# Setup counts tile ends instead of edges, layer 3's attention loop is issued in another order, and ScalarE scales a scalar part in layer 1

## The chip, the cores and the metric

The kernel runs on one core of one Trainium2 chip. The metric is the device time of one execution in microseconds (us). The core has five engines that run their own instruction queues and meet at semaphores: TensorE (PE, matmuls, with PEld for its weight loads), VectorE (DVE), ScalarE (ACT), GpSimd (POOL, which here also issues every gather by index), and SyncE (SP, which issues the plain transfers). The profile is of one execution.

## The reference, cut to what matters

A graph network of four layers over 12,500 nodes with 160 features (64 scalars and 32 vectors of 3) and 200,000 edges sorted by destination:

```python
h = relu(layernorm(x)); x = x + L0(h, ...)   # messages summed over dst
h = relu(layernorm(x)); x = x + L1(h, ...)   # attention over the edges of each node, 4 heads
h = relu(layernorm(x)); x = x + L2(h, ...)   # messages summed over dst
h = relu(layernorm(x)); x = x + L3(h, ...)   # attention, 8 heads, then a feed-forward part
```

Each edge of layers 1 and 3 gathers a row of its source and one of its destination and adds them (`ms`, `mv`), multiplies them with weights made from edge features (layer 3: a small network with two normalisations, `h = silu(_ln(edge_scalars @ rw1 + rb1))`, twice, then `@ rw3`), forms scalar, dot and cross products with the edge's own vector, applies linear maps, and gets attention logits `a`. A softmax over the edges of a destination weights the values, which are then summed:

```python
ns = segment_sum(vs * a[..., None], edge_dst)
nv = segment_sum(vv * a[..., None, None], edge_dst)
```

Layer 1 has a second round of products and maps on the gated values: `out_s = w_ss * s * y0`, with `s = silu`-gated scalars and `y0` the edge's scalar attribute.

## The kernel before

Edges are padded to 200,704 = 1568 tiles of 128 (`T`); four tiles (`G`) make a block, so an edge loop has 392 rounds (`S`). Nodes are 98 tiles of 128 (`NT`). The program is a chain of phases, each its own block of five engine programs with a barrier between: `setup`; then for each layer `node_phase` (normalise, make the tables that edges gather from), an edge phase (`edge_conv` in layers 0 and 2, `edge_attention` in 1 and 3) and `carry_phase` (a scan over tiles); then a last `node_phase`. In the profiled execution layer 1's edge loop lies between about 3400 and 8910 us and layer 3's between about 12,400 and 18,260 us.

**Sums by destination.** Edges are sorted by `dst`, so an edge tile leaves running sums per edge, and a node reads two rows: the one of its last edge (`e.last`) and, if its edges began in an earlier tile, the carry of that tile (`e.carry`). `setup` works these row numbers out. For each of the 200,704 edges it makes a one-hot of `dst % 128` (`is_lo`) and one of `dst // 128` (`is_hi`), in 392 rounds of four columns, and PE sums their products into `counts` (nodes as 128 x 98, by 1568 matmuls). A triangle matmul and a scan make running sums, and some fifteen dependent DVE instructions on 128 x 98 turn them into `e.last` and `e.carry`. `setup` also loads everything that stays in SBUF (`loaded`, nine transfers), stores `pens` (resets for the softmax scans) and writes single rows of zeros.

**Order of work.** `rounds(engine, stages, total)` issues in every iteration i the stages of its list in that order; a stage with lag l works on round i - l. So each engine's queue is the list, over and over, and an engine waits wherever an instruction at its queue's head is not ready. Layer 3's stages:

- PE: `weights` (edge weights), `ex` (turns the exponents `arg` and the shift `shb`), `turn` (turns the products x1, x2, x3 into `ring`; the third turn waits for ACT's copy of the first, as both use one bank), `maps_al` (logit inputs), `zt` and `z` (the small network: turn, and two 64-column matmul groups), `maps_at` (logits; needs DVE's `bends`), `maps_sv` (value maps, needs `joint` of the round before), `sums` (sum within the tile).
- ACT: `exps` (exp of `arg`), `wrap` (copies 64 columns of `m`), `spread` (copies what `ex` turned), `turn`, `bends` (tanh), `silu`, `squares`, `joint` (copies sums to `out`), `same_dst` (four squares and a relu, for a matrix of equal destinations).
- DVE: `scaled` (zn = ps_n * rs, needs POOL's rs), `product_a` (three products of `m`; the second needs `wrap`), `joint` (values times attention), `bends`, `product_b` (eight products and sums), `hidden`, `variance`, `add_rows` (source row + destination row = `m`), `shifts` (two scans and `arg`).
- POOL: eight gathers by index a round (`fetch`), then `power` (rs = ve to the power -1/2), which needs `variance`. Both are in a plain list.

Layer 1's loop is of the same kind. Its DVE stage `second` holds, among 13 instructions, `z1 = z23 * y0` on 128 x 256, where `z23[:, :, 0:64]` comes from ACT's stage `halves` as tanh/2 + 1/2. POOL adds the rows there.

**Layer 0's node phase** has 98 rounds: DVE `stats` (three instructions), POOL `rs` and `nb` (rs to the power -1/2, shift), ACT `hidden` and copies, PE turns and table maps, DVE `store_tables`.

## Time and profile before

| | us |
|---|---|
| median of 3 executions | 18921.55 (18896.64 to 18934.07) |
| profiled execution, its own time | 18927.58 |
| its span | 18925.9 |
| PE busy | 15308.6 (81%) |
| DVE busy | 15149.4 (80%) |
| POOL busy | 12776.9 (68%) |
| ACT busy | 10265.7 (54%) |

The busy share is an average over phases with different limits, so each edited phase has to be read by itself. A row of the timeline gives start, duration, engine, line, the instruction and, in brackets, how long its engine sat idle before it and what ended the wait. A windows row gives the stretch, its length, the busy time and count of PE, PEld, DVE, ACT and POOL, PEclk, the DMA engines' busy share and GB/s. PEclk is the clock granted to TensorE, as a share of 2.4 GHz: 1.00 is 2.4 and 0.50 is 1.2 GHz.

### The profile page before, as it was taken

The numbers are of one execution on the slowest core, as the hardware profiler recorded it, in microseconds if no ns is written. First come the engines' busy times: TensorE is split into PE (matmuls) and PEld (weight loads), VectorE is DVE, ScalarE is ACT, GpSimd is POOL, SyncE is SP. The second block draws the span as 40 slices with busy tenths as digits, with TensorE's granted clock in tenths as the row PEclk, the third lists the DMA queues.
The fourth block names the chain that finished last, engine by engine and source line by source line (L and its number), as shares of the span: only waits on it lengthen the run. The fifth ranks groups of instructions, "written<-read, shape, count | busy, mean of one in ns | idle before, by whom it ended". The sixth has DMA issues, their size and how long they took to land. (4 is left out here: it accounts for less than half of the span.)

```text
span 18925.9 us, 407357 instructions
## 1 busy us (share of the span) xinstructions
PE 15308.6 (81%) x94843; PEld 12310.7 (65%) x94843; DVE 15149.4 (80%) x37017; ACT 10265.7 (54%) x26963; POOL 12776.9 (68%) x11958
## 2 busy tenths in 40 slices
PE   4899987899999999998655655768888888888867
PEld 2555555688888888887455555456766676667655
DVE  9688874799999999998677777477777777777767
ACT  0444444566776676665355555445555555555545
POOL 0577766777777777775577777556666667666645
PEclk9899998999999999999577777889999989999988
DMA  0599983433333333333378888333333333333323
GB/s 36 149 264 262 263 242 104 91 98 98 98 98 97 98 98 98 97 98 78 70 217 239 240 242 238 87 91 100 97 100 100 99 97 101 100 100 98 100 73 61
DMA packets 2142800, 2421.92 MB, mean 128 GB/s; under 512 B 311506, under 2 KB 1680567, under 8 KB 2142199
## 3 DMA queue, kind: packets, MB, share of 16 engines
q1 hardware_dynamic: 1622006, 1379.54, 23.7%
q0 software_dynamic: 520576, 1040.31, 23.1%
q14 instruction: 182, 1.48, 0.0%
q8 instruction: 36, 0.59, 0.0%
HBM read 1623.88 MB, written 794.75 MB: 128 GB/s over the span
## 5 line engine op out<-in xcount | busy, mean ns | idle before, releaser
L644 POOL DMA_INDIRECT edge_row<-table_src,setup_src_cols x3136 | 3424.8, 1092 | 955.5 <-issue 857.7
L1076 POOL DMA_INDIRECT edge_row<-table_src,setup_src_cols x3136 | 3175.1, 1012 | 1180.0 <-issue 868.1
L1076 POOL DMA_INDIRECT edge_row<-table_dst,setup_dst_cols x3136 | 3198.2, 1020 | 955.6 <-issue 955.0
L691 PE MATMUL edge_ps_a<-edge_msg,edge_same 128*128 128x384 f32 (+1 forms) x6272 | 1978.3, 445 | 1076.4 <-DVE edge_msg L814 758.0
L691 PEld LDWEIGHTS edge_ps_a<-edge_msg,edge_same 128*128 128x128 f32 x6272 | 1191.9, 222 | 1718.3 <-issue 1012.9
L720 ACT COPY edge_out<-edge_ps_a 128x384 f32<-128x384 f32 (+1 forms) x2352 | 1050.2, 462 | 930.9 <-PE edge_ps_a L691 924.9
L1091 POOL TENSOR_TENSOR edge_rs<-edge_ve,setup_minus_half 128x8 f32<-128x8 f32 (+1 forms) x394 | 897.5, 2278 | 956.9 <-DVE edge_ve L1495 956.6
L1366 ACT COPY edge_out<-edge_ring 128x328 f32<-128x328 f32 (+1 forms) x1568 | 677.7, 432 | 1518.8 <-PE edge_ring L1223 1444.3
L1234 PE MATMUL edge_ps_v<-edge_w_v,edge_x2t 128*128 128x64 f32 x6272 | 1318.4, 295 | 23.1 <-DVE edge_msg L1591 10.0
L1235 PE MATMUL edge_ps_v<-edge_w_v,edge_x3t 128*128 128x64 f32 x6272 | 1318.2, 295 | 0.0
L1223 PE MATMUL edge_ring<-edge_msg,edge_same 128*128 128x164 f32 (+1 forms) x6272 | 1279.5, 342 | 26.7 <-DVE edge_msg L1591 5.7
L1127 PE MATMUL edge_ring<-setup_ident,edge_x 128*128 128x128 f32 x6272 | 968.2, 277 | 313.6 <-ACT edge_x1t L1314 313.5
L1223 PEld LDWEIGHTS edge_ring<-edge_msg,edge_same 128*128 128x128 f32 x6272 | 1018.9, 209 | 138.1 <-ACT edge_z3t L1314 117.9
L1234 PEld LDWEIGHTS edge_ps_v<-edge_w_v,edge_x2t 128*128 128x128 f32 x6272 | 1054.3, 211 | 46.3 <-DVE edge_msg L1591 37.3
L1235 PEld LDWEIGHTS edge_ps_v<-edge_w_v,edge_x3t 128*128 128x128 f32 x6272 | 1055.2, 211 | 0.0
L1127 PEld LDWEIGHTS edge_ring<-setup_ident,edge_x 128*128 128x128 f32 x6272 | 699.1, 142 | 477.3 <-issue 477.3
L1536 DVE TENSOR_TENSOR edge_t<-edge_m,setup_ea_cols 128x384 f32<-128x384 f32 x784 | 440.2, 562 | 686.2 <-ACT edge_m L1319 686.2
L797 DVE TENSOR_TENSOR edge_u<-edge_row,setup_ea_cols 128x1024 f32<-128x1024 f32 x392 | 480.9, 1227 | 546.1 <-DMA edge_row<-table_src,setup_src_cols 527.5
L1086 POOL TENSOR_TENSOR edge_m<-edge_row 128x640 f32<-128x640 f32 x392 | 740.9, 1890 | 231.0 <-issue 211.1
L711 ACT ACTIVATE edge_sig<-edge_ps_w 128x640 f32<-128x640 f32 x392 | 275.6, 703 | 1044.4 <-PE edge_ps_w L676 841.3
L1242 PE MATMUL edge_ps_l<-edge_x1t,edge_w_al 128*128 128x512 f32 (+1 forms) x1568 | 834.2, 614 | 5.3 <-DVE edge_arg L1641 4.4
L676 PE MATMUL edge_ps_w<-edge_w_rad,edge_feat 128*128 128x160 f32 x3136 | 712.5, 390 | 13.4 <-DMA edge_feat<-in_ea_rows 13.4
(402 smaller groups left out, 45922.8 us busy)
## 6 DMA issues: line engine op xcount, KB each, us to landing
edge_dst_b<-in_dst_rows SPq DMA_DIRECT2D x1568, 256.0 KB, 4.9
edge_rows<-edge_out SPq DMA_DIRECT2D x784, 384.0 KB
edge_rows<-edge_out SPq DMA_DIRECT2D x392, 352.0 KB
edge_rows<-edge_out SPq DMA_DIRECT2D x392, 336.0 KB, 4.2
edge_rows<-edge_out SPq DMA_DIRECT2D x392, 320.0 KB, 3.9
edge_row<-table_src,setup_src_cols POOLq DMA_INDIRECT x6272, 4.8
edge_feat<-in_ea_rows SPq DMA_DIRECT2D x392, 130.0 KB
edge_pen<-resets SPq DMA_DIRECT2D x3136, 16.1 KB
```

Source lines behind the costliest of these rows:

```text
L644: pool.indirect_dma_start(row[:, p, g, :], None, e.tsrc[layer], bass.IndirectOffsetOnAxis(ap=e.src[:, t:t + 1], axis=0))\
L676: mm = nc.tensor.matmul(ps_w[:, b, g, 0:(192 if L0 else W)], lhs, w_b[:, :] if L0 else w_a[:, :], start=True, stop=True)
L691: mm = nc.tensor.matmul(ps_a[:, bank, 0:MW], same[:, b, g], msg[:, b, g], start=True, stop=True)
L720: nc.scalar.copy(out[:, b, per * u:per * u + per], ps_a[:, at[0]:at[-1] + 1, 0:MW])\
L1076: pool.indirect_dma_start(row[:, b, k, g, :], None, table, bass.IndirectOffsetOnAxis(ap=cols[:, t:t + 1], axis=0))\
L1086: nc.gpsimd.tensor_tensor(m[:, b, :, 0:W], row[:, b, 0], row[:, b, 1], ALU.add).then_inc(KM.sem, 1)
L1091: nc.gpsimd.tensor_tensor(rs[:, k0:k1, :].rearrange("p k g -> p (k g)"), ve[:, k0:k1, :].rearrange("p k g -> p (k g)"), e.mhalf[:, 0:G * ( ...
L1127: t = tp(ring[i][:, g * P:(g + 1) * P], a2[:, g, P * (k - 1):P * k], e.ident[:, :])
L1223: t = mm(bank[:, 256 * g:256 * g + MW], same[:, b, 2 * k + g], msg[:, b, 2 * k + g], start=True, stop=True)
L1234: mm(ps_v[:, g, 0:64], xt[:, g * P:(g + 1) * P], wv[:, 0, :], start=True, stop=True)
L1235: t = mm(ps_v[:, g, 64:128], yt[:, g * P:(g + 1) * P], wv[:, 1, :], start=True, stop=True)
L1242: mm(ps_l[0:P if L1 else C0, :], w_al[:, :], x1t[:, :], start=True, stop=True).then_inc(PM.sem, 1)
```

## The change

It has three parts.

1. **Setup.** One-hots are made of the last destination of every tile only: 1568 values, laid out as 112 x 14, in one pair of DVE instructions and 14 matmuls. Their running sum is, for each node, the tile that its last edge lies in (`tile_of`, put into `e.carry`). How many edges of that tile are at or below the node is found in layer 0's node phase: POOL gathers for each of the 98 node tiles the 128 destinations of each node's tile (`fetch_tile`), DVE compares and counts (`count_upto`, two instructions on 128 x 128), and behind the loop PE shifts the result by one node (`up`, `corner`) and a chain of 15 DVE instructions makes `e.last` and `e.carry`.
2. **Layer 1.** The DVE instruction for `z1[:, :, 0:64]` goes. ACT makes it behind `halves`, from `sh` (the tanh): y0 * sh + y0, four instructions of 128 x 64, and the weights `w_s2` behind it are halved. PE's `turn2` waits for it (`AM`, "zy").
3. **Layer 3.** The lists of PE, ACT and DVE stand in another order. `wrap` and `add_rows` both work one round further ahead of the products than the order within an iteration made them do before.

```diff
@@ setup
-            rounds(dve, [(hots, 0)], S)
-            dve.wait_ge(counted, S)
+            tt(is_lo[:, :, :], iota[0:TP, :].unsqueeze(1).to_broadcast([TP, TQ, P]),
+               lo[:, :].unsqueeze(2).to_broadcast([TP, TQ, P]), ALU.is_equal).then_inc(hot, 1)
+            tt(is_hi[:, :, :], iota[0:TP, 0:NT].unsqueeze(1).to_broadcast([TP, TQ, NT]),
+               hi[:, :].unsqueeze(2).to_broadcast([TP, TQ, NT]), ALU.is_equal).then_inc(hot, 1)
+            dve.wait_ge(loaded, 9 * 16)
...
@@ tensor
-            rounds(pe, [(count, 1)], S)
+            for q in range(TQ):
+                mm = nc.tensor.matmul(counts[:, 0:NT], is_lo[:, q], is_hi[:, q], start=q == 0, stop=q == TQ - 1)
...
@@ node_phase, gpsimd
+            def fetch_tile(r):
+                p, k = r % RB, r // RB
+                if k:
+                    wait(pool, NC_, r - RB, "upto")
+                    pool.wait_ge(rows_in[p], 16 * k)
+                    pool.nop(nofuse=True)
+                pool.indirect_dma_start(trow[:, p, :], None, d["dst_rows"].rearrange("a (t f) -> (a t) f", f=P),
+                                        bass.IndirectOffsetOnAxis(ap=e.carry[:, r:r + 1], axis=0)).then_inc(rows_in[p], 16)
+
             for i in range(-1, NT + lag_h):
                 r = i - lag_x
+                if layer == 0 and i + 1 < NT:
+                    fetch_tile(i + 1)
...
@@ node_phase, vector
+            def count_upto(r, p, k):
...
+                done(tt(upto[:, b, :], trow[:, p, :], node_id[:, bass.ds(r, 1)].to_broadcast([P, P]), ALU.is_le))
+                wait(dve, NC_, r, "upto")
+                dve.nop(nofuse=True)
+                done(nc.vector.tensor_reduce(both[:, 1, bass.ds(r, 1)], upto[:, b, :], AX.X, ALU.add))
...
-                   ([(stats, lag_x)] if opens else []), NT, RB)
+                   ([(stats, lag_x)] if opens else []) + ([(count_upto, 3)] if layer == 0 else []), NT, RB)
...
@@ edge_attention, layer 1: tensor, scalar, vector
             def turn2(r, b, n):
                 wait(pe, VM, r, "o0b")
+                wait(pe, AM, r, "zy")
...
+                for g in range(G):
+                    y0 = y0s[:, bass.ds(r * G + g, 1)]
+                    ins = af(z1[:, g, 0:C0], sh[:, g, 0:C0], ACT.Identity, scale=y0, bias=y0)
+                ins.then_inc(AM.sem, 1)
...
-                wait(dve, AM, r, "z")
-                done(tt(z1[:, :, 0:C0], z23[:, :, 0:C0], y0.to_broadcast([P, G, C0]), ALU.mult))
...
@@ edge_attention, layer 3: tensor, scalar, vector
-                   [(weights, LW), (ex, LE), (turn, LT), (maps_al, LT), (zt, 1), (maps_at, LT),
-                    (z, 0), (maps_sv, LT), (sums, LJ)], S, extra=((zt, z), 2) if not L1 else ((), 0))
+                   [(weights, LW), (ex, LE), (turn, LT), (maps_al, LT), (zt, 1), (z, 0),
+                    (maps_at, LT), (maps_sv, LT), (sums, LJ)], S, extra=((zt, z), 2) if not L1 else ((), 0))
...
-                   [(exps, LE), (wrap, LP), (spread, LJ), (turn, LT), (bends, LT), (silu, 1), (squares, 0),
-                    (joint, LJ), (same_dst, LJ - 1)], S, extra=((silu, squares), 2) if not L1 else ((), 0))
+                   [(exps, LE), (spread, LJ), (turn, LT), (bends, LT), (silu, 1), (squares, 0),
+                    (same_dst, LJ - 1), (wrap, LP - 1), (joint, LJ)], S, extra=((silu, squares), 2) if not L1 else ((), 0))
...
-                   [(scaled, 1), (product_a, LP), (joint, LJ), (bends, LT), (product_b, LP),
-                    (hidden, 1), (variance, 0), (add_rows, LP - 1), (shifts, LT)], S,
+                   [(scaled, 1), (add_rows, LP - 1), (product_a, LP), (product_b, LP), (joint, LJ), (bends, LT),
+                    (hidden, 1), (variance, 0), (shifts, LT)], S,
```

In layer 3's round PE's queue read so before, from the logit inputs (`edge_al`) on; `edge_ps_l<-edge_bend` is `maps_at`, `edge_ps_n` is `z`:

```order
L1242 MATMUL edge_ps_l<-edge_x1t,edge_w_al 64x512
L1158 MATMUL edge_ring<-setup_ident,edge_zn 128x128 x4
L1262 MATMUL edge_ps_l<-edge_bend,edge_w_ad 32x128 x4
L1142 MATMUL edge_ps_n<-edge_w,edge_feat 128x64 x4
L1142 MATMUL edge_ps_n<-edge_w,edge_h1t 128x64 x4
L1229 MATMUL edge_ps_s<-edge_w_s,edge_x1t 128x64 x4
```

And now, with the line numbers of the changed kernel:

```order
L1205 MATMUL edge_ps_l<-edge_x1t,edge_w_al 64x512
L1120 MATMUL edge_ring<-setup_ident,edge_zn 128x128 x4
L1104 MATMUL edge_ps_n<-edge_w,edge_feat 128x64 x4
L1104 MATMUL edge_ps_n<-edge_w,edge_h1t 128x64 x4
L1225 MATMUL edge_ps_l<-edge_bend,edge_w_ad 32x128 x4
L1192 MATMUL edge_ps_s<-edge_w_s,edge_x1t 128x64 x4
```

The instruction that needs DVE's `bends` has moved behind the eight matmuls of `z`.

DVE's queue in layer 3 around the end of one iteration and the start of the next, before (`edge_ve` is `variance`, `edge_zn` is `scaled`, `edge_m<-edge_row` is `add_rows`, `edge_msg` is `joint`):

```order
L1495 TENSOR_SCALAR edge_ve<-edge_ve 128x8
L1523 TENSOR_TENSOR edge_m<-edge_row 128x4x160
L1634 SCALAR_TENSOR_TENSOR edge_shf<-edge_pen,edge_ps_l 128x128
L1638 SCALAR_TENSOR_TENSOR edge_shb<-edge_pen,edge_shf 128x128
L1641 TENSOR_TENSOR edge_arg<-edge_ps_l,edge_shb 128x128
L1502 TENSOR_TENSOR edge_zn<-edge_ps_n,edge_rs 128x2x4x64
L1534 TENSOR_TENSOR edge_dot<-edge_m,setup_ea_cols 128x384
L1536 TENSOR_TENSOR edge_t<-edge_m,setup_ea_cols 128x384
L1539 TENSOR_TENSOR edge_t<-edge_m,setup_ea_cols 128x384
L1585 TENSOR_TENSOR edge_msg<-edge_ps_s,edge_msg 128x4x64
```

And now:

```order
L1465 TENSOR_SCALAR edge_ve<-edge_ve 128x8
L1602 SCALAR_TENSOR_TENSOR edge_shf<-edge_pen,edge_ps_l 128x128
L1606 SCALAR_TENSOR_TENSOR edge_shb<-edge_pen,edge_shf 128x128
L1609 TENSOR_TENSOR edge_arg<-edge_ps_l,edge_shb 128x128
L1472 TENSOR_TENSOR edge_zn<-edge_ps_n,edge_rs 128x2x4x64
L1493 TENSOR_TENSOR edge_m<-edge_row 128x4x160
L1504 TENSOR_TENSOR edge_dot<-edge_m,setup_ea_cols 128x384
L1506 TENSOR_TENSOR edge_t<-edge_m,setup_ea_cols 128x384
L1509 TENSOR_TENSOR edge_t<-edge_m,setup_ea_cols 128x384
L1521 TENSOR_TENSOR edge_x<-edge_m,edge_ps_w 128x4x64
```

`add_rows` no longer stands between `variance` and `scaled`, and `product_b` (`edge_x`) follows `product_a`, ahead of `joint`.

ACT's queue in layer 3 at the same seam, before (`edge_out` is `joint`, `edge_same` `same_dst`, `edge_arg` `exps`, `edge_m` `wrap`):

```order
L1291 ACTIVATE edge_sq<-edge_ps_n 128x512
L1366 COPY edge_out<-edge_ring 128x2x168 x2
L1355 ACTIVATE edge_same<-edge_dst_b,setup_ea_cols 128x128 x4
L1359 ACTIVATE edge_same<-edge_same 128x512
L88 UNCONDITIONAL_BRANCH
L88 ISA
L1333 ACTIVATE edge_arg<-edge_arg 128x128
```

And now:

```order
L1254 ACTIVATE edge_sq<-edge_ps_n 128x512
L1320 ACTIVATE edge_same<-edge_dst_b,setup_ea_cols 128x128 x4
L1324 ACTIVATE edge_same<-edge_same 128x512
L1284 COPY edge_m<-edge_m 128x4x64
L1331 COPY edge_out<-edge_ring 128x2x168 x2
L88 UNCONDITIONAL_BRANCH
L88 ISA
L1298 ACTIVATE edge_arg<-edge_arg 128x128
```

`same_dst` and `wrap` now stand ahead of the copies of the sums, and the exponents directly behind these.

## Rows read from the trace of the kernel before

**Rows 1.** Windows: 13 quick rounds, 6 long ones, layer 3's loop, layer 1's.

```profile
14472.70:14653.10 180.40, 146.31 (x1094) 121.04 (x1093) 150.68 (x325) 102.74 (x248) 130.20 (x115) 1.00 0.38 105
13516.20:13620.00 103.80, 90.37 (x506) 78.39 (x505) 69.64 (x150) 47.41 (x114) 63.24 (x58) 0.77 0.34 88
12462.80:18257.80 5795.00, 4817.06 (x32758) 4039.81 (x32757) 4517.03 (x9748) 3084.12 (x7420) 3947.49 (x3492) 0.92 0.37 99
3471.40:8907.60 5436.20, 5091.13 (x39032) 4409.70 (x39031) 5095.46 (x11700) 3800.12 (x10145) 3973.08 (x3479) 1.00 0.37 97
```

**Rows 2.** Timeline of setup and of the first instruction behind it.

```profile
42.90 0.98 DVE L244 TENSOR_SCALAR setup_hi_i<-setup_dst_cols 128x1568 int32<-128x1568 int32 x1 [42.90 <-DMA setup_node_attr<-in_attr]
46.63 1.78 DVE L250 TENSOR_TENSOR setup_chain<-setup_ends 128x1568 f32<-128x1568 int32 x1
51.77 0.63 DVE L263 TENSOR_TENSOR setup_is_lo<-setup_iota,setup_lo 128x512 bf16<-128x512 f32 x1
...
55.94 0.55 SPq L219 DMA_DIRECT2D carry_rows<-setup_crow  x2
...
475.36 0.26 DVE L272 COPY setup_cnt<-counts 128x98 f32<-128x98 f32 x1 [0.60 <-PE counts L317]
...
483.20 0.40 POOL L1933 MEMSET node_w_open<- 128x256 f32 x2 [481.00 <-POOLq L106]
```

**Rows 3.** Timeline of POOL in two rounds of layer 0's node phase.

```profile
601.85 0.55 POOL L1952 TENSOR_TENSOR node_rs<-node_mv,setup_minus_half 128x1 f32<-128x1 f32 x1 [1.17 <-DVE node_mv L2336]
604.00 0.55 POOL L1952 TENSOR_TENSOR node_rs<-node_mv,setup_minus_half 128x1 f32<-128x1 f32 x1 [1.25 <-DVE node_mv L2336]
```

**Rows 4.** Waits, 4000 to 8500 us of layer 1: total, times, longest.

```profile
PE edge_ring L1127 <- ACT edge_x1t L1314: 129.9, 323, 0.5
PE edge_ps_v L1234 <- DVE edge_msg L1591: 7.2, 18, 0.5
...
DVE edge_msg L1585 <- ACT edge_out L1346: 112.7, 184, 1.3
```

**Rows 5.** Timeline of ACT in one round of layer 1.

```profile
6018.58 1.03 ACT L1376 ACTIVATE edge_wy<-edge_ps_w,setup_ea_cols 128x96 f32<-128x96 f32 x4
6020.88 0.17 ACT L1343 COPY edge_msg<-edge_ps_s 128x16 f32<-128x16 f32 x1 [1.27 <-PE edge_ps_s L1204]
```

**Rows 6.** Timeline of PE in a quick round of layer 3.

```profile
14514.23 0.30 PE L1203 MATMUL edge_ps_s<-setup_ident,edge_arg 128*128 128x128 f32 x1 [1.25 <-ACT edge_arg L1333]
...
14519.25 0.42 PE L1262 MATMUL edge_ps_l<-edge_bend,edge_w_ad 128*32 128x128 f32 x8 [1.03 <-DVE edge_bend L1596]
```

**Rows 7.** Timeline of DVE in the same round.

```profile
14512.51 0.69 DVE L1502 TENSOR_TENSOR edge_zn<-edge_ps_n,edge_rs 128x512 f32<-128x512 f32 x1 [0.42 <-POOL edge_rs L1091]
...
14514.42 0.56 DVE L1536 TENSOR_TENSOR edge_t<-edge_m,setup_ea_cols 128x384 f32<-128x384 f32 x1 [0.75 <-ACT edge_m L1319]
...
14518.42 0.68 DVE L1596 SCALAR_TENSOR_TENSOR edge_bend<-edge_bend,edge_ps_l 64x512 f32<-64x512 f32 x1 [0.73 <-ACT edge_bend L1387]
...
14523.87 0.17 DVE L1495 TENSOR_SCALAR edge_ve<-edge_ve 128x8 f32<-128x8 f32 x1
14524.06 0.83 DVE L1523 TENSOR_TENSOR edge_m<-edge_row 128x640 f32<-128x640 f32 x1
...
14526.45 0.69 DVE L1502 TENSOR_TENSOR edge_zn<-edge_ps_n,edge_rs 128x512 f32<-128x512 f32 x1 [0.32 <-POOL edge_rs L1091]
```

**Rows 8.** Timeline of POOL there: the last of eight gathers, and the power.

```profile
14521.60 0.95 POOL L1076 DMA_INDIRECT edge_row<-table_dst,setup_dst_cols  x1 [0.30 <-issue]
14524.12 2.29 POOL L1091 TENSOR_TENSOR edge_rs<-edge_ve,setup_minus_half 128x8 f32<-128x8 f32 x1 [1.57 <-DVE edge_ve L1495]
```

**Rows 9.** Windows in one long round: `maps_at` and `z`, then the next four stages.

```profile
13538.10:13540.70 2.60, 2.60 (x28) 2.40 (x29) 2.60 (x9) 0.92 (x2) 0.10 (x1) 1.00 0.15 39
13540.70:13547.50 6.80, 6.80 (x31) 6.80 (x31) 5.18 (x10) 0.83 (x2) 4.05 (x3) 0.50 0.08 18
```

**Rows 10.** The page's part 5: POOL's addition of rows in layer 1.

```profile
L1086 POOL TENSOR_TENSOR edge_m<-edge_row 128x640 f32<-128x640 f32 x392 | 740.9, 1890 | 231.0 <-issue 211.1
```

More of the change, by code:

```diff
@@ L303, in _ @@
[L303 to L308 removed]
+            nc.vector.tensor_copy(e.carry[:, :], tile_of[:, :]).then_inc(vec, 1)
@@ L310, in _ @@
         @block.tensor
         def _(pe):
-            def count(r, b, n):
-                pe.wait_ge(hot, 2 * r + 2)
-                for g in range(G):
-                    first = isinstance(r, int) and r == 0 and g == 0
-                    final = isinstance(r, int) and r == S - 1 and g == G - 1
-                    mm = nc.tensor.matmul(counts[:, 0:NT], is_lo[:, b, g], is_hi[:, b, g],
-                                          start=first, stop=final)
-                mm.then_inc(counted, 1)
@@ L1318, in wrap @@
                 wait(act, KM, r, "m")
+                if not early(r):
+                    wait(act, VP, r - 2, "vs")
                 copy(m[:, b, :, W:W + 64], m[:, b, :, 64:128]).then_inc(AW.sem, 1)
@@ L1744, in node_phase @@
             ps_g = ps("ps_g", [P, 512])
+        if layer == 0:
+            trow = tmp("tile_row", [P, RB, P], I32)
+            upto = tmp("upto", [P, 2, P])
+            both = tmp("tile_and_count", [P, 2, NT])
+            prv = tmp("previous", [P, 2, NT])
+            node_id = tmp("node_id", [P, NT])
+            up = tmp("up", [P, P])
+            corner = tmp("corner", [P, P])
+            end, beg, has, w0, w1, til = (tmp(n, [P, NT]) for n in ("end", "beg", "has", "w0", "w1", "til"))
+            til_i = tmp("til_i", [P, NT], I32)
+            ps_p = ps("ps_previous", [P, 512])
+            rows_in = [e.pool_dma_sem(tag + f"tile_row_in{b}") for b in range(RB)]
+            masks = sem("masks")
+            NC_ = Steps(sem("vec_counts"), ["upto", "cnt"])
+            turned, fin = sem("pe_previous"), sem("vec_last_rows")
         if opens:
@@ L2085, in _ @@
                    ([(warm, 0)] if join and inner else []), NT, RB)
+            if layer == 0:
+                pe.wait_ge(masks, 5)
+                pe.wait_ge(fin, 1)
+                wait(pe, NC_, NT - 1, "cnt")
+                ps_b = ps_p[:, 0:2 * NT].rearrange("p (a n) -> p a n", a=2)
+                mm(ps_b, up[:, :], both[:, :, :], start=True, stop=False)
+                mm(ps_b[:, :, 1:NT], corner[:, :], both[:, :, 0:NT - 1], start=False, stop=True).then_inc(turned, 1)
         @block.scalar
```

125 lines of the change are left out of this document (68 added, 57 removed).

## Prediction

> **What bounds the kernel now.** I read the page first for the phases, then windows over each loop, then the waits, then a round of each edited phase row by row. Four places are touched, and each has its own limit.
>
> Setup: the timeline shows the last load landing at 42.90, a DVE chain from 46.63 to 51.77, then the one-hots; the counts are copied at 475.36 and the node phase starts at 483.20 [rows 2]. So 424 us are 392 rounds of one-hots, about 1.08 us each, and DVE is the bound: nothing else works there.
>
> Layer 0's node phase: a round takes 604.00 - 601.85 = 2.15 us, and POOL sits idle for 1.17 to 1.25 of it, waiting for DVE [rows 3]. The round is a loop of dependencies through the engines, and none of them is full.
>
> Layer 1: 5436.2 us over 391 rounds are 13.90 a round; PE is busy for 5091.13 of them, 94%, at a granted clock of 1.00, and DVE for 5095.46, 13.03 a round [rows 1]. PE's waits are mostly for ring copies by ACT (129.9 us over 323 rounds for the first turn, 0.40 a round); it waits for DVE's `joint` only 7.2 us in 323 rounds [rows 4]. PE is the bound, with DVE close behind.
>
> Layer 3: 5795.00 over 391 rounds are 14.82 a round, at a mean clock of 0.92 [rows 1]. That mean hides two kinds of rounds. Thirteen quick ones in a row took 180.40, 13.88 each, at 1.00; six long ones took 103.80, 17.30 each, at 0.77 [rows 1]. (14.82 - 13.88) / 3.42 makes 27% throttled rounds. In a quick round PE works 146.31 / 13 = 11.25 us [rows 1], and its idle time of 2.63 has two large pieces: 1.25 at `ex` for ACT's exponents and 1.03 at `maps_at` for DVE's bends [rows 6]. DVE in the same round waits 0.42 for POOL's rs, 0.75 for ACT's `wrap`, 0.18 for the copied sums and 0.73 for ACT's tanh [rows 7]. No engine is full in a quick round: it is a loop with hand-overs. In a throttled round the clock is at 1.00 through `maps_at` and `z`, PE having been idle before them, and at 0.50 for the 6.80 us of the next stages [rows 9]. At full speed these 6.80 would be 3.40, which is the whole 3.42 by which a throttled round is longer.
>
> **Setup.** The 424 us go. What stays: loads to 42.90, those DVE instructions of the chain that make pens and zeros, and the stores on SP's queue, whose last is issued at 55.94 and takes 0.55 [rows 2]. The new pair of one-hots has 14 x 128 and 14 x 98 columns; at 0.63 us for 512 columns [rows 2] these are 2.2 and 1.7 us, and they need only `dst`, so they lie under the load of the features. With 14 matmuls and the scan they end before SP's last store. I put the end of setup at 56 against 483.20: -427. The bounds are -400 (the pair of one-hots is slow by its broadcast of f32 and the stores wait for it) and -440 (setup ends with the loads).
>
> **Layer 0's node phase.** POOL gets one gather in each of 98 rounds. A gather is 0.95 of work with 0.30 of issue, seen in layer 3 [rows 8]: 1.25, about as long as POOL's idle time of 1.17 to 1.25 [rows 3]. It is issued ahead of the round's `rs`, so if it starts late it pushes `rs`. DVE gets two instructions of 128 columns, of which 512 columns take 0.69 [rows 7]: about 0.5 together. Bounds: nothing, if both fall in idle time, and 98 x 1.25 = +123, if the whole gather stands in the loop. I take 0.5 a round, +50, since the gather fits its gap but DVE's half microsecond is in the loop. Behind the loop the chain which today is the tail of setup, 475.36 to 483.20 or 7.84 us [rows 2], is run again, with one matmul more: +8.
>
> **Layer 1.** DVE loses an instruction of 0.42. ACT gets four of 128x64. The nearest row is four of 128x96 in 1.03 us [rows 5], so 0.9 or 1.0; ACT has an idle gap of 1.27 in the round's second half [rows 5], which covers it. If the cover is gone, 0.3 a round arrive late at `turn2`, +118. PE is the bound, so DVE's gain counts only where PE waits for DVE: 7.2 / 323 = 0.02 a round at least [rows 4], 0.42 at most if DVE were the bound all along. DVE's 13.03 and its 112.7 / 323 = 0.35 of waiting for copies [rows 1, 4] leave it 0.5 of slack in 13.90, so I stay near the lower end: 0.1 a round, -39.
>
> **Layer 3.** What the new order does, by queue. On DVE `add_rows` (0.83 [rows 7]) leaves the stretch between `variance` and `scaled`, where POOL's power stands: 2.29, from 14524.12 to 14526.41 [rows 8], and the next `scaled` starts at 14526.45 [rows 7]. It now fills DVE's time behind `scaled`. `wrap` is one round earlier, so the 0.75 falls away. `product_b` stands between `product_a` and `joint`, so the wait of 0.18 for the sums is covered, and the tanh has been ready for long when `bends` comes: the 0.73 falls away too. From `scaled` (14512.51) to the end of `variance` (14524.04) it takes 11.53 now [rows 7]; less 0.75, 0.18 and 0.73, less about 0.25 of overlap between neighbours that a wait had cut, with 0.83 for `add_rows` added, this is 10.65 at most; counting starts to starts I get 10.48 and use that. Then comes POOL: `variance` ends at 14524.04 and the next `scaled` could start at 14526.45 [rows 7]. That is 2.41, in other rounds up to 2.46, taken as 2.45, of which `shifts` fills 1.2 and DVE waits for the rest. Together 12.93, against 13.88. This is a closed loop of DVE and POOL, and PE with 11.25 of work is no longer in it: it idles for 1.68 in a quick round. On PE `z` now stands ahead of `maps_at`, so a late `bends` does not hold `z` and with it `squares`, `variance` and the power. On ACT the exponents stand directly behind the copies of the sums, no longer behind `same_dst`, which shortens the 1.25 at `ex`. POOL's last gather ends at 14522.55, 1.57 before the next power [rows 8]; the new round is 0.95 shorter, so POOL is nearly full as well, with some 0.4 to 0.6 to spare.
>
> Now the clock. A throttled round costs PE 3.42 more; with 1.68 of idle to eat, the loop gets 1.74 longer: 14.67. With the present 27% of throttled rounds the mean is 12.93 + 0.27 x 1.74 = 13.40. With all rounds throttled it is 14.67, still below 14.82. PE's idle time changes from three pieces to fewer and longer ones, near `maps_at`, just where the clock falls now [rows 9], so I take a somewhat larger share, 38%: 13.6. Worth 392 x (14.82 - 13.6) = -478. Bounds: 12.93 (-741) and 14.67 (-59).
>
> The rows say that the clock falls behind a stretch with an idle PE and small matmuls. The Trainium skill, "TensorE: Matmul & The Clock Gate", section "What's actually happening", says that the throttled state is the default and that activity releases it. By that rule a PE with 11.25 us of the same work in a shorter round is denser, and the clock should fall less often: the sum by it would use 12.93, by the row 13.6. The trace agrees with the rule as far as layer 1 goes, 94% busy at 1.00 [rows 1].
>
> The sum: -427 + 50 + 8 - 39 - 478 = -886. The profiled execution took 18927.58 and would take 18042; the median lies 6 us below it, so 18,035, rounded to 18,030.
>
> **The rivals.**
>
> A, the clock no longer falls. For it: PE is denser, 11.25 of 12.93 or 87% against 81% of a quick round now, and layer 1 at 94% keeps 1.00 [rows 1]. Against it: PE's remaining idle time comes together in one piece. Then layer 3 is at 12.93, -741, and the time is 18,921 - 408 - 741 = 17,770.
>
> B, the order buys less, as POOL becomes the bound. POOL is busy 3947.49 / 391 = 10.10 in layer 3, so a gather there takes (10.10 - 2.29) / 8 = 0.98; in layer 1, where DVE hardly rests, POOL's 3973.08 / 391 = 10.16 [rows 1] with an addition of 1.89 [rows 10] leave 1.03 a gather. With a gather of 1.03 and 0.30 between them POOL needs 2.29 + 0.2 + 8 x 1.33 = 13.1, which is more than 12.93, and then every gather that DVE holds up counts. Between this and the 14.67 of the low clock in every round, near the upper one, I put 14.3: 392 x 0.52 = -204, and 18,310. Against it: the DVE loop keeps a wait of 1.2 in which POOL is undisturbed. The Trainium skill, "SBUF — State Buffer", section "Who interferes with whom", has GpSimd's descriptor writing untouched by such DVE instructions with two inputs, which speaks against this rival; layer 1's longer gathers are the measured hint to the contrary.
>
> C, ACT comes late in layer 1. PE's waits for ring copies are its largest there [rows 4], and the new instructions stand between ACT's others. At 0.3 a round instead of -0.1 it is 157 us more: 18,190.
>
> D, slower: with one long idle piece of PE ahead of `maps_at` the clock falls in every round and stays at 0.50 for more than one stretch, so that each costs 3.42 over the quick round's 13.88 as today. Then 17.30 x 392 against 14.82 x 392 is +972, and the whole 18,921 - 408 + 972 = 19,485. It decides the sign from a mean round of 14.82 + 408 / 392 = 15.86 on. Against it: 14.67 is what one fall a round costs by my loop; it would need two.
>
> That the change does nothing is excluded for setup, whose 424 us have no cover.
>
> **How the numbers follow.** Likeliest, layer 3 at 13.3 to 13.9: 0.50, 17,910 to 18,150. A 0.15, B 0.20, C 0.10, D 0.05. The range has A and B within it and what node phase and setup add: 17,740 to 18,380; C lies inside, D outside. About 0.2%, 38 us, is what a measurement of this kernel can tell from no change. Faster by more than that: 0.94. Within it: 0.01. Slower: D, 0.05.
>
> **What would show it.** Setup: the node phase begins near 56; a start above 85 means that the new one-hots are not covered. Node phase: rounds of 2.65, POOL's idle time gone. Layer 1: rounds of 13.8 at clock 1.00, and no row of PE at `turn2` waiting for ACT. Layer 3: DVE has one wait left, for rs, near 1.2; the waits for `wrap`, the sums and the tanh are gone; PE's wait at `ex` is small; quick rounds of 12.9; and throttled ones of 14.7, in three or four of ten. Quick rounds of 13.5 with POOL's power no longer waiting for DVE would be rival B; a mean clock of 1.00 in layer 3 is A, one below 0.8 is D. What would make the prediction wrong above all is the share of throttled rounds, since each tenth of it is 0.17 us a round, 68 us in all, and the quick round's length, where 0.1 is 39 us.

## The result, and the profile after

The changed kernel takes 19347.8 us (median of 3 runs, 19322.69 to 19349.79) against 18921.55: a ratio of 1.0223, with a 95% interval of 1.0200 to 1.0247. The change makes the kernel 426 us slower; the forecast was 18,030, which is 891 us faster. The profiled execution took 19322.69 us, its span is 19321.0.

| from, to | before, us | after, us | difference | forecast |
|---|---|---|---|---|
| start to layer 0's node phase | 483.20 | 55.74 | -427.5 | -427 |
| that phase with the moved chain | 215.1 | 262.7 | +47.6 | +58 |
| from there to layer 1's first round | 2761.8 | 2734.2 | -27.6 | 0 |
| layer 1, 391 rounds | 5440.9 | 5447.0 | +6 | -39 |
| layer 3, 391 rounds | 5792.6 | 6592.7 | +800 | -478 |
| all else | 4232.4 | 4228.7 | -4 | 0 |

The rows are from the two profiled executions (395 us apart, the medians 426); an attention loop is counted from its first backward scan (`edge_shb`) on DVE to its last.

The timeline of setup after the change (columns as before the change):

```profile
3.17 2.02 DVE L248 TENSOR_TENSOR setup_is_lo<-setup_iota,setup_lo 112x1792 bf16<-112x1792 f32 x1
5.11 1.58 DVE L250 TENSOR_TENSOR setup_is_hi<-setup_iota,setup_hi 112x1372 bf16<-112x1372 f32 x1
...
51.29 0.21 DVE L276 CAST setup_carry_row<-setup_tile_of 128x98 int32<-128x98 f32 x1
55.74 0.40 POOL L1916 MEMSET node_w_open<- 128x256 f32 x2 [53.54 <-POOLq L106]
```

The pair of one-hots lies at 3 to 7 us, under the load, and the node phase begins at 55.74 in place of 483.20 [rows 2].

POOL in layer 0's node phase:

```profile
99.80 1.03 POOL L1971 DMA_INDIRECT node_tile_row<-in_dst_rows,setup_carry_row  x1 [0.46 <-issue]
100.86 0.58 POOL L1935 TENSOR_TENSOR node_rs<-node_mv,setup_minus_half 128x1 f32<-128x1 f32 x1
...
103.33 0.58 POOL L1935 TENSOR_TENSOR node_rs<-node_mv,setup_minus_half 128x1 f32<-128x1 f32 x1
```

A round is 103.33 - 100.86 = 2.47 us, and POOL's wait of 1.17 to 1.25 for DVE is gone: in nearly every round it waits for no other engine any more. The 2.15 of [rows 3] was one of the longer rounds of before. From the first `rs` to the last (491.42 to 687.78 before, 64.32 to 302.49 now) the mean is 2.02 before and 2.46 now. The granted clock of the whole phase is 0.54 now and was 0.73; with POOL waiting for nobody, that does not set these rounds.

The windows of layer 3's loop and of layer 1's, then three stretches within layer 3's loop, the second and third from one round (stretch, length, busy time and count of PE, PEld, DVE, ACT, POOL, then PEclk, the DMA share and GB/s):

```profile
12051.85:18644.51 6592.66, 5572.05 (x32751) 4908.04 (x32751) 4429.73 (x9748) 3081.57 (x7418) 3756.19 (x3493) 0.80 0.33 87
3052.60:8499.60 5447.00, 5109.97 (x39065) 4423.16 (x39066) 5099.99 (x11324) 4277.00 (x11711) 3948.09 (x3488) 1.00 0.37 97
```

```profile
14501.50:14504.40 2.90, 2.90 (x11) 2.72 (x11) 0.66 (x2) 0.74 (x3) 2.29 (x3) 0.55 0.57 156
14504.60:14514.40 9.80, 7.27 (x60) 5.77 (x59) 7.42 (x17) 6.84 (x16) 3.78 (x4) 1.00 0.31 90
14514.40:14521.40 7.00, 7.00 (x27) 6.75 (x27) 3.96 (x8) 1.17 (x3) 5.82 (x5) 0.52 0.42 105
```

Layer 3's rounds are 6592.66 / 391 = 16.86 us, against 14.82 [rows 1], at a mean clock of 0.80 against 0.92. The clock now falls to its lower level (1.2 GHz) about once in every round: the records of the granted clock have 390 falls in 391 rounds, and 116 before. As a rule it falls behind `z` and the idle time that follows, while PE is in `maps_sv` (367 of the 390), and comes back within `weights` (353).

DVE in one round of layer 3:

```profile
14499.34 0.69 DVE L1472 TENSOR_TENSOR edge_zn<-edge_ps_n,edge_rs 128x512 f32<-128x512 f32 x1 [0.49 <-POOL edge_rs L1053]
...
14501.61 0.55 DVE L1509 TENSOR_TENSOR edge_t<-edge_m,setup_ea_cols 128x384 f32<-128x384 f32 x1
14506.81 0.42 DVE L1521 TENSOR_TENSOR edge_x<-edge_m,edge_ps_w 128x256 f32<-128x256 f32 x1 [4.65 <-PE edge_ring L1089]
...
14511.48 0.67 DVE L1566 SCALAR_TENSOR_TENSOR edge_bend<-edge_bend,edge_ps_l 64x512 f32<-64x512 f32 x1
...
14514.23 0.17 DVE L1465 TENSOR_SCALAR edge_ve<-edge_ve 128x8 f32<-128x8 f32 x1
```

PE in the same round:

```profile
14502.03 2.70 PE L1133 MATMUL edge_ps_w<-edge_w_rad,edge_h2t 128*128 128x224 f32 x8
...
14506.15 0.63 PE L1089 MATMUL edge_ring<-setup_ident,edge_x 128*128 128x128 f32 x4 [0.33 <-ACT edge_x1t L1277]
...
14509.04 1.06 PE L1104 MATMUL edge_ps_n<-edge_w,edge_h1t 128*128 128x64 f32 x8
14512.30 0.42 PE L1225 MATMUL edge_ps_l<-edge_bend,edge_w_ad 128*32 128x128 f32 x8 [2.21 <-DVE edge_bend L1566]
```

DVE's waits for `wrap`, the sums and the tanh [rows 7] are gone, as forecast. But a new one of 4.65 us stands at the first instruction of `product_b` (L1521), for PE's third turn. PE in its turn waits 2.21 us at `maps_at` for `bends`, where it waited 1.03 [rows 6]. The two waits are links of one ring. `product_b` writes x1 and x23, which exist once. It begins with two waits (cut to layer 3's lines):

```python
if not L1:
    wait(dve, PW, r, "w")
if not early(r, 1):
    wait(dve, PX, r - 1, "x3")
```

The first is for PE's weights of the same edges, the second for PE to have turned the x of the round before. In the old list `product_b` stood behind `bends`, and both waits were met by then. DVE's and PE's rows of before, in the round of [rows 6, 7], show it: the third turn ends at 14516.63, and the first instruction of `product_b` begins 2.4 us later, with no idle time ahead of it:

```profile
14519.02 0.40 DVE L1551 TENSOR_TENSOR edge_x<-edge_m,edge_ps_w 128x256 f32<-128x256 f32 x1
```

```profile
14516.00 0.63 PE L1127 MATMUL edge_ring<-setup_ident,edge_x 128*128 128x128 f32 x4 [0.48 <-ACT edge_x1t L1314]
```

In the new list `joint` and `bends` stand behind it. So the round is now: third turn (PE, ends 14506.78), `product_b`, `joint` and `bends` (DVE, 14506.81 to 14512.15), then `maps_at`, `maps_sv`, `sums`, `weights`, `ex` and the turns (PE) until the next third turn ends. Nothing of this overlaps, and POOL waits near 5 us a round for `variance`.

### The profile page after: what moved, and what is told of

Its sections match the earlier page's. It is cut to its first block and busy times, and to the rows that moved or that the text cites. A ratio compares the mean times of both kernels' runs of the same rounds, so it can differ in the third digit from the quotient of the medians.

```text
span 19321.0 us, 405710 instructions
## 1 busy us (share of the span) xinstructions
PE 15886.4 (82%) x93293; PEld 13096.2 (68%) x93293; DVE 14694.4 (76%) x36045; ACT 10749.5 (56%) x28531; POOL 12621.5 (65%) x12061
## 5 line engine op out<-in xcount | busy, mean ns | idle before, releaser
L1053 POOL TENSOR_TENSOR edge_rs<-edge_ve,setup_minus_half 128x8 f32<-128x8 f32 (+1 forms) x394 | 652.8, 1657 | 1946.3 <-DVE edge_ve L1465 1946.2
L1186 PE MATMUL edge_ring<-edge_msg,edge_same 128*128 128x164 f32 (+1 forms) x6272 | 1619.9, 410 | 26.8 <-DVE edge_msg L1561 6.0
L1521 DVE TENSOR_TENSOR edge_x<-edge_m,edge_ps_w 128x256 f32<-128x256 f32 x392 | 164.9, 421 | 1818.8 <-PE edge_ring L1089 1818.8
L1198 PE MATMUL edge_ps_v<-edge_w_v,edge_x3t 128*128 128x64 f32 x6272 | 1529.5, 335 | 0.0
L1197 PE MATMUL edge_ps_v<-edge_w_v,edge_x2t 128*128 128x64 f32 x6272 | 1505.1, 330 | 19.2 <-DVE edge_msg L1561 2.6
L1186 PEld LDWEIGHTS edge_ring<-edge_msg,edge_same 128*128 128x128 f32 x6272 | 1322.5, 262 | 138.4 <-ACT edge_z3t L1277 117.8
L1198 PEld LDWEIGHTS edge_ps_v<-edge_w_v,edge_x3t 128*128 128x128 f32 x6272 | 1255.8, 248 | 0.0
L1197 PEld LDWEIGHTS edge_ps_v<-edge_w_v,edge_x2t 128*128 128x128 f32 x6272 | 1219.2, 241 | 52.7 <-DVE edge_msg L1561 48.8
L1225 PE MATMUL edge_ps_l<-edge_bend,edge_w_ad 128*32 128x128 f32 x6272 | 339.2, 287 | 863.6 <-DVE edge_bend L1566 863.6
L1133 PE MATMUL edge_ps_w<-edge_w_rad,edge_h2t 128*128 128x224 f32 x3136 | 964.8, 471 | 3.1 <-DVE edge_h2t L1485 3.1
L1133 PEld LDWEIGHTS edge_ps_w<-edge_w_rad,edge_h2t 128*128 128x128 f32 x3136 | 870.5, 285 | 56.1 <-DVE edge_h2t L1485 3.3
```

Of the source, the lines that this page charges most:

```text
L1053: nc.gpsimd.tensor_tensor(rs[:, k0:k1, :].rearrange("p k g -> p (k g)"), ve[:, k0:k1, :].rearrange("p k g -> p (k g)"), e.mhalf[:, 0:G * ( ...
L1133: t = mm(ps_w[:, g, 0:224], lhs, w_rad[:, :], start=True, stop=True)
L1186: t = mm(bank[:, 256 * g:256 * g + MW], same[:, b, 2 * k + g], msg[:, b, 2 * k + g], start=True, stop=True)
L1197: mm(ps_v[:, g, 0:64], xt[:, g * P:(g + 1) * P], wv[:, 0, :], start=True, stop=True)
L1198: t = mm(ps_v[:, g, 64:128], yt[:, g * P:(g + 1) * P], wv[:, 1, :], start=True, stop=True)
```

## The experiments

All ratios are to the kernel before on the same chip (medians 18896 to 18910 us there). Numbers of rounds are of 391 in layer 3, from the trace.

Two explanations are put against each other. Theory T is the ring: `product_b` holds `joint` and `bends` back until PE's third turn, PE's `maps_at` waits for these, and the idle time lets the clock fall. Rival C of the experiments (not rival C of the prediction, which is about layer 1) is that `z` ahead of `maps_at` makes the clock fall, whatever DVE does.

### Where the loss is

Layer 3's three lists as before, the rest changed.

```diff
-                   [(scaled, 1), (add_rows, LP - 1), (product_a, LP), (product_b, LP), (joint, LJ), (bends, LT),
-                    (hidden, 1), (variance, 0), (shifts, LT)], S,
+                   [(scaled, 1), (product_a, LP), (joint, LJ), (bends, LT), (product_b, LP),
+                    (hidden, 1), (variance, 0), (add_rows, LP - 1), (shifts, LT)], S,
```

(and PE's and ACT's lists likewise)

> The changed kernel with layer 3's three lists as they were before; setup and layer 1 stay changed. Both theories put the whole loss into layer 3: in the two traces setup and layer 0's node phase give 407 us, layer 1 takes 6, layer 3's loop takes 800. So 18,921 - 405 = about 18,515, with layer 3's rounds at 14.8 us. A time above 18,700 would mean that the loss came from somewhere else.

Measured: 18510.7 us (18490.43 to 18527.49), ratio 0.9781 (0.9761 to 0.9802); layer 3's rounds 14.90. Setup with the counting in the node phase and layer 1's part are worth 399 us together, and the new lists as a whole cost 19,348 - 18,511 = 837.

### `product_b` behind `bends`

```diff
-                   [(scaled, 1), (add_rows, LP - 1), (product_a, LP), (product_b, LP), (joint, LJ), (bends, LT),
+                   [(scaled, 1), (add_rows, LP - 1), (product_a, LP), (joint, LJ), (bends, LT), (product_b, LP),
```

> The changed kernel, and in DVE's list of layer 3 product_b alone is put back behind bends. Theory T (a serial loop: product_b now stands ahead of joint and bends, and it waits for PE's weights and for PE's third turn, so that PE's maps_at gets its bends only after turn, product_b, joint and bends in a row, and PE's clock falls as a consequence): the wait of 4.65 us at product_b goes, PE's wait of 2.21 us at maps_at too, and the mean round is 13.0 to 14.0 us, 17,830 to 18,220 in all. Rival C (the clock falls because z stands ahead of maps_at, whatever DVE does): a clock near 0.80 and a fall in every round, rounds of at least 14.7, 18,500 or more.

Measured: 17571.79 us (17561.36 to 17579.44), ratio 0.9289 (0.9270 to 0.9307). One entry of DVE's list is worth 1776 us against the changed kernel. The windows of layer 3 and of layer 1 in this run:

```profile
12030.30:16889.50 4859.20, 4470.77 (x32732) 3657.78 (x32730) 4493.52 (x9749) 3105.52 (x7418) 3867.31 (x3494) 1.00 0.43 118
3061.30:8470.30 5409.00, 5087.94 (x39069) 4418.21 (x39070) 5029.34 (x11325) 4278.34 (x11714) 4002.29 (x3488) 1.00 0.37 98
```

DVE and PE in a round, DVE first:

```profile
14501.43 0.67 DVE L1566 SCALAR_TENSOR_TENSOR edge_bend<-edge_bend,edge_ps_l 64x512 f32<-64x512 f32 x1
14502.03 0.41 DVE L1521 TENSOR_TENSOR edge_x<-edge_m,edge_ps_w 128x256 f32<-128x256 f32 x1
...
14509.03 0.69 DVE L1472 TENSOR_TENSOR edge_zn<-edge_ps_n,edge_rs 128x512 f32<-128x512 f32 x1 [0.55 <-POOL edge_rs L1053]
```

```profile
14501.26 1.06 PE L1104 MATMUL edge_ps_n<-edge_w,edge_h1t 128*128 128x64 f32 x8
14502.25 0.43 PE L1225 MATMUL edge_ps_l<-edge_bend,edge_w_ad 128*32 128x128 f32 x8
```

Both waits are gone, the round is 4859.20 / 391 = 12.43 us, and the clock falls 4 times in the whole loop. `z` still stands ahead of `maps_at`, so rival C is refuted. The round is shorter than theory T's 13.0 to 14.0; a part of this is POOL's power, on which there are experiments below.

### Two buffers for x

```diff
-        x1 = tmp("x1", [P, G, 96])
-        x23 = tmp("x23", [P, G, 256])
+        x1 = tmp("x1", [P, NX, G, 96])          # NX = 2 in layer 3
+        x23 = tmp("x23", [P, NX, G, 256])
...
-                if not early(r, 1):
-                    wait(dve, PX, r - 1, "x3")
+                if not early(r, NX):
+                    wait(dve, PX, r - NX, "x3")
```

> The changed kernel with x1 and x23 (what product_b writes and PE turns) double in layer 3, and product_b waiting for the third turn of the round before the last. No list is changed. Theory T: of the two things that product_b waits for, the later one (the third turn, which starts 1.6 us after the weights end and ends 2.2 us after them) is gone, the weights remain; the round gets at most 2.2 us shorter, 14.6 where the clock still falls each time, 18,470 in all; down to 13.0 if the clock also stays up. Rival C: rounds of 16.8 and 19,350 as before, since nothing of PE's order is changed.

Measured: 18038.93 us (18022.59 to 18047.42), ratio 0.9537 (0.9518 to 0.9556). With all three lists untouched, one wait less is worth 1309 us. What remains is the wait for the weights, in every second round, as DVE's timeline shows:

```profile
14501.84 0.42 DVE L1523 TENSOR_TENSOR edge_x<-edge_m,edge_ps_w 128x256 f32<-128x256 f32 x1 [2.21 <-PE edge_ps_w L1134]
```

The mean round is 13.64, more than 2.2 us shorter. The expectation took one kind of round; there are two. The clock falls 194 times in 391 rounds; a quarter of the rounds or more take 12.08 us, and another quarter 15.22. So the bound of 14.6 was too high because only every second round pays for the clock.

### PE's list as before

```diff
-                   [(weights, LW), (ex, LE), (turn, LT), (maps_al, LT), (zt, 1), (z, 0),
-                    (maps_at, LT), (maps_sv, LT), (sums, LJ)]
+                   [(weights, LW), (ex, LE), (turn, LT), (maps_al, LT), (zt, 1), (maps_at, LT),
+                    (z, 0), (maps_sv, LT), (sums, LJ)]
```

> The changed kernel with PE's list of layer 3 as before (maps_at ahead of z), DVE's and ACT's lists changed. Theory T: maps_at waits for bends as long as ever, and z's 1.9 us now stand behind it in the same serial loop; rounds of 17 to 18.8 us, 19,430 to 20,100 in all. Rival C: the clock no longer falls in every round and the mean is back at 14.8 or less, 18,520 or less.

Measured: 20704.18 us (20698.92 to 20710.49), ratio 1.0943 (1.0922 to 1.0964); rounds of 20.44 at a clock of 0.73.

```profile
14512.10 0.43 PE L1225 MATMUL edge_ps_l<-edge_bend,edge_w_ad 128*32 128x128 f32 x8 [3.92 <-DVE edge_bend L1566]
```

PE waits 3.92 us ahead of `maps_at` in place of 2.21, and `z` is a link of the ring. The direction is theory T's and against rival C; the size is 600 us beyond the upper end. `z`'s 1.9 are part of 3.6 more a round; the clock, lower for longer (0.73 against 0.80), would account for the rest; this is read from the clock's records (it stays low for 10.2 us or more in all rounds, against mostly 6.8) and not shown by a run of its own. So the new place of `z` was good for the changed kernel, by 1356 us.

### Filling PE's idle time

```diff
             def maps_at(r, b, n):
+                for _ in range(0 if L1 else 2):
+                    mm(ps_l[C0:2 * C0, P:SB], w_al[:, :], x1t[:, P:SB], start=True, stop=True)
```

> The changed kernel, its lists as they are, and two matmuls without a use (64 x 384 each, into a part of the logits' bank that nothing reads) in PE's queue ahead of layer 3's maps_at, where PE now idles for 2.21 us. Theory T': the serial loop of 16.8 us is 13.4 at full clock and 3.4 of low clock, and the low clock is a consequence of the idle PE. So the clock stays at 1.00, rounds are 13.4 to 13.7 and the total 18,000 to 18,150. Rival: PE's speed is not what sets the loop, or the clock falls anyway: 16.5 us or more a round, 19,200 or more.

Measured: 18067.62 us (18059.17 to 18074.87), ratio 0.9554 (0.9529 to 0.9578). PE's timeline and the window over the loop:

```profile
14508.20 1.50 PE L1223 MATMUL edge_ps_l<-edge_x1t,edge_w_al 128*64 128x384 f32 x4
14510.45 0.43 PE L1227 MATMUL edge_ps_l<-edge_bend,edge_w_ad 128*32 128x128 f32 x8 [0.74 <-DVE edge_bend L1568]
```

```profile
12044.80:17389.80 5345.00, 4879.61 (x34308) 3898.54 (x34307) 4433.06 (x9749) 3081.61 (x7418) 3820.07 (x3493) 0.99 0.39 108
```

1.50 us of useless work a round save 1280 us: rounds of 13.67 at a clock of 0.99, with DVE's list, and so the ring, as it was. PE still waits 0.74 us ahead of `maps_at`. So a round of 16.86 is 13.67 of ring at full clock, and 3.2 of clock, which the idle time of 2.21 brings about. The Trainium skill, "TensorE: Matmul & The Clock Gate", section "What's actually happening", has the throttled state as the default, released by activity; the trace agrees, 0.99 with the filling against 0.80.

### Layer 1's part

```diff
-                for g in range(G):
-                    y0 = y0s[:, bass.ds(r * G + g, 1)]
-                    ins = af(z1[:, g, 0:C0], sh[:, g, 0:C0], ACT.Identity, scale=y0, bias=y0)
-                ins.then_inc(AM.sem, 1)
...
+                wait(dve, AM, r, "z")
+                done(tt(z1[:, :, 0:C0], z23[:, :, 0:C0], y0.to_broadcast([P, G, C0]), ALU.mult))
```

> The kernel with bends ahead of product_b (17,572 us), and layer 1's part of the change taken back: DVE makes z1's scalar part again, ACT does not. The prediction's term says that the part is worth 39 us: 17,611. The rival says that DVE was not what layer 1 waits for and ACT not full either, so nothing: 17,572. Above 17,590 it is worth something, below 17,550 it costs.

Measured: 17606.38 us (17594.14 to 17614.76), ratio 0.9308 (0.9288 to 0.9328). Its parent's ratio is 0.9289 (0.9270 to 0.9307); the intervals overlap, the ranges of the times do not. The window of layer 1 without the part:

```profile
3063.70:8511.95 5448.25, 5096.06 (x39067) 4417.06 (x39068) 5118.72 (x11716) 3805.06 (x10152) 3971.94 (x3487) 1.00 0.37 97
```

5448.25 against 5409.00 of the parent: 39 us, and 35 between the medians. But the parent ran on another chip. In the three other profiles from the chip of this run (the filled one and the two of the next section) layer 1 took 5425 to 5430 with the part, so there the gain is 18 to 24. On the remaining chips of the experiments it took 5406 to 5409 with the part. In the changed kernel's own profile it took 5447.00, against 5440.9 before, so that pair alone shows no gain. The part helps, then, by some 20 to 40 us in most pairs; why the changed kernel's own profile is longer is open.

### PE's and ACT's lists under the good DVE list

PE's list as before (as above), and in another kernel ACT's:

```diff
-                   [(exps, LE), (spread, LJ), (turn, LT), (bends, LT), (silu, 1), (squares, 0),
-                    (same_dst, LJ - 1), (wrap, LP - 1), (joint, LJ)]
+                   [(exps, LE), (wrap, LP), (spread, LJ), (turn, LT), (bends, LT), (silu, 1), (squares, 0),
+                    (joint, LJ), (same_dst, LJ - 1)]
```

> The kernel with bends ahead of product_b (17,572 us, rounds of 12.43), with PE's list as before: maps_at ahead of z. DVE gives bends 1.8 us after PE could start z, so PE idles for 1.8 and does z behind it: 13.9 to 14.8 us a round, 18,150 to 18,500. If PE's list had no part in the gain, 17,572.

> The kernel with bends ahead of product_b (17,572 us, rounds of 12.43), with ACT's list as before: exps behind same_dst, wrap behind exps. The exponents come 0.8 to 1.0 us later for PE's ex, and wrap is late for product_a: 13.3 to 14.0 us a round, 17,900 to 18,200. If ACT's list had no part in the gain, 17,572.

Measured: PE's list 17825.22 us (17734.91 to 17986.21), ratio 0.9410 (0.9379 to 0.9441), rounds of 13.41 in the profiled execution, which is the longest of the four; ACT's list 17719.88 us (17700.60 to 17732.19), ratio 0.9366 (0.9342 to 0.9391), rounds of 12.79. Both new lists help, by 253 and 148 us, each less than expected. With PE's old list half the rounds are at 12.58 or below and the clock falls 90 times, with rounds above 17 where it is low: `bends` is not 1.8 us late in the quick ones, as the expectation had it, and the loss is that of the clock.

### POOL's power beside `add_rows`

Both edits are in DVE's list of the good kernel: `add_rows` back behind `variance`, or ahead of `scaled`.

```diff
-                   [(scaled, 1), (add_rows, LP - 1), (product_a, LP), (joint, LJ), (bends, LT), (product_b, LP),
-                    (hidden, 1), (variance, 0), (shifts, LT)], S,
+                   [(scaled, 1), (product_a, LP), (joint, LJ), (bends, LT), (product_b, LP),
+                    (hidden, 1), (variance, 0), (add_rows, LP - 1), (shifts, LT)], S,
```

```diff
-                   [(scaled, 1), (add_rows, LP - 1), (product_a, LP), (joint, LJ), (bends, LT), (product_b, LP),
+                   [(add_rows, LP - 1), (scaled, 1), (product_a, LP), (joint, LJ), (bends, LT), (product_b, LP),
```

> The kernel with bends ahead of product_b (17,572 us), with add_rows back behind variance, beside POOL's power. In the trace of before, where add_rows (two inputs in SBUF) begins 0.06 us ahead of the power, a power takes 2.29 us; in the changed kernel and in this one's parent, where the scans stand there, 1.66. Theory P (add_rows holds the power up): the power is back at 2.29 in this run, add_rows lies in the time in which DVE waits for it anyway, and the round is 12.31 to 12.5 (12.43 less 0.74 for add_rows more 0.63 for the power): 17,525 to 17,600. Rival: the power's 2.29 had another cause (the clock, the gathers): it stays at 1.66 and the round is 11.9 to 12.2, bounded by POOL: 17,370 to 17,480.

> The kernel with bends ahead of product_b (17,572 us), with add_rows ahead of scaled instead of behind it: behind the scans, while the power already runs and DVE otherwise waits 0.55 us for it. Theory P (one of the two holds the other up until it ends): the power stays at 1.66 and add_rows ends only after it, so scaled comes later by what add_rows takes and nothing is gained: 17,550 to 17,850. Rival: they run side by side, the wait of 0.55 is filled, and the round is 11.9 to 12.2: 17,370 to 17,480.

Measured: `add_rows` behind `variance` 17541.42 us (17534.64 to 17545.01), ratio 0.9281 (0.9264 to 0.9298), rounds of 12.37; ahead of `scaled` 17593.34 us (17578.28 to 17603.96), ratio 0.9309 (0.9290 to 0.9327), rounds of 12.48. The first is the fastest version of this series, 7.2% below the kernel before, though its interval overlaps that of its parent. Its list for DVE is, entry for entry, the one of the kernel before. So what this version gains in layer 3 (rounds of 12.37, against 14.90 with all three lists as before) comes from PE's and ACT's new lists alone, and nothing in DVE's new order was worth having: with `bends` back ahead of `product_b`, the new place of `add_rows` gains nothing either (12.43). Its DVE, then its POOL:

```profile
14502.59 0.41 DVE L1465 TENSOR_SCALAR edge_ve<-edge_ve 128x8 f32<-128x8 f32 x1
14502.78 0.83 DVE L1493 TENSOR_TENSOR edge_m<-edge_row 128x640 f32<-128x640 f32 x1
...
14505.25 0.69 DVE L1472 TENSOR_TENSOR edge_zn<-edge_ps_n,edge_rs 128x512 f32<-128x512 f32 x1 [0.41 <-POOL edge_rs L1053]
```

```profile
14503.09 2.04 POOL L1053 TENSOR_TENSOR edge_rs<-edge_ve,setup_minus_half 128x8 f32<-128x8 f32 x1
```

The power is 2.06 at the median, not 2.29: it now begins 0.31 into `add_rows`, not 0.06. At its start 0.52 of `add_rows` are left, 0.77 before; 2.04 - 0.52 = 1.52 and 2.29 - 0.77 = 1.52 are the same. The same 1.52 to 1.53 comes out in nearly all of the 361 rounds of this version in which a power begins beside `add_rows`, mostly with 0.40 to 0.56 of it left. So `add_rows` does hold the power up, until it ends, and the size follows from what is left of it.

In the second kernel the power stays at 1.67, and `add_rows` does not run beside it:

```profile
14511.39 0.82 DVE L1493 TENSOR_TENSOR edge_m<-edge_row 128x640 f32<-128x640 f32 x1 [0.92 <-DMA edge_row<-table_dst,setup_dst_cols]
```

```profile
14509.61 1.68 POOL L1053 TENSOR_TENSOR edge_rs<-edge_ve,setup_minus_half 128x8 f32<-128x8 f32 x1
```

The power ends at 14511.29 and `add_rows` begins at 14511.39. The time is what P expects, but the profile names another cause: the rows of the last gather, issued 1.8 us earlier, have not landed. In 126 rounds `add_rows` begins while the power still runs, up to 0.54 ahead of its end, and still takes 0.82. So in its last 0.54 us the power does not hold `add_rows` up, and P's second half does not hold there: only the other direction is seen. An `add_rows` that begins earlier within a power was not run.

## Why the prediction was wrong

**Setup**: right. -427.5 against -427; the one-hots take 2.02 and 1.58 us where 2.2 and 1.7 were worked out, and they lie under the load. One reading was wrong without a consequence: "nothing else works there" overlooks PE, which was busy for 199 of the 423 us; DVE was the bound all the same, busy for all of them.

**Layer 0's node phase**: 10 us too high, +47.6 with the chain against +58. Between first and last `rs` the phase grew by 41.8 us, 0.43 a round and not 0.5; behind the last `rs` it grew by 5.4, not 8. The reason that was given does not hold: it put the half microsecond down to DVE and had the gather fit POOL's gap. DVE waits for others in the new round, POOL for nobody; a gather with its issue is longer (1.03 and 0.46 us) than the gap was, and POOL's own work is the round. That both ways give nearly the same number is luck.

**Layer 1**: the term of -39 lies at the upper end of what the experiments show, 18 to 39, and the changed kernel's own profile shows none of it. PE does not wait for ACT at `turn2`'s new semaphore there, so rival C of the prediction did not come about.

**Layer 3**: wrong, and with it the sign of the whole. The step that failed is "`product_b` stands between `product_a` and `joint`, so the wait of 0.18 for the sums is covered, and the tanh has been ready for long when `bends` comes". It moved `product_b` past `joint` and `bends` and asked which waits of these two it covers, but not what `product_b` itself waits for, and what stands behind it now. In the trace of before `product_b` had no wait, because it came 2.4 us after the third turn; its two waits were in the code all the same. The sum of 12.93 took DVE's durations and left out a link to PE. (Its terms add up to 10.45 up to `variance`, not to "10.65 at most"; it used 10.48, so nothing hangs on this.) From it came "PE with 11.25 of work is no longer in it", "it idles for 1.68" and "the loop gets 1.74 longer" at a low clock: PE is in the ring, has no idle time in it that could take up the 3.42, and the low clock is paid in full. The ring at full clock is 13.67 and not 12.93, which alone would still be faster than 14.82; the clock adds 3.2, in every round and not in 38% of them. That a low clock would first eat up idle time of PE was also against the rows of before: there PE had 2.63 of idle time in a quick round, and a long round was longer by the whole 3.42 [rows 1].

**Rival D** has the outcome, 17.30 a round and 19,485 against 16.86 and 19,348, and its cause, a fall in every round. It was given 0.05, since "14.67 is what one fall a round costs by my loop; it would need two". One is enough. Its number is close partly by luck: it added 3.42 to the old quick round of 13.88, and the new ring at full clock happens to take 13.67.

**The steps that held** are those on the other lists: `z` ahead of `maps_at` is worth 1356 us beside the ring and 253 without it, ACT's list 148. With `product_b` behind `bends` the loop that was forecast is there: DVE has one wait, for rs, and it is 12.43 us where 12.93 stood. From `scaled` to the end of `variance` it takes 10.57 (medians of the trace), where 10.48 was taken. From there to the next `scaled` it takes 1.87 and not 2.45, as POOL's power is 1.66 and not 2.29: `add_rows` no longer holds it up, which the sum had not counted.

**The rule of the Trainium skill weighed there**, on activity and the clock, would have given 12.93. It is not refuted: PE did not get denser, as the same work was spread over 16.86 us with an idle piece of 2.21, and with PE kept busy the clock stayed up.

The 27.6 us saved from the node phase to layer 1's first round come from code that is not edited, and no run was made for them. With this same code layer 1's loop begins anywhere from 3052 to 3074 us in the profiles of this series, so a part of them is scatter.

## What to carry to other kernels

When an instruction is moved ahead of others in an engine's queue, list its own waits, also those that cost nothing now, and who waits for what stands behind it; a buffer that exists once ties its writer to its reader in the round before. If this closes a ring through two engines, add the ring up before adding up an engine. A low clock is paid in full where TensorE is in the ring, 3.2 us a round here; then a second buffer (1309 us here), another place in the list (1776) or even useless matmuls in the gap (1280) are worth far more than what they cost. And when several queues are reordered at once, put each back by itself: here two of the three lists carried the whole gain, and the third, DVE's, turned it into a loss.
